# One order list for five engines rewritten, and probability transposes cut from 128 to 113 rows

## The diff under test

The list is rewritten from its first to its last entry; each step only stands elsewhere. The beginning and the end of the list, and the two code edits:

```diff
 SCHEDULE = """
-load_xf:0:0 load_xf:0:1 load_w:0:0 load_w:0:1 load_w:0:7 zero_ffn:0:0 gn_square:0:0 gn_sums:0:0 load_w:0:2 masks:0:0
-zero_prob:0:0 group_mean:0:0 gn_stat:0:0 gn_square:0:1 gn_sums:0:1 zero_e2:0:0 gn_moments:0:0 gn_stat:0:1
-gn_moments:0:1 gn_rstd:0:0 gn_center:0:0 q_bias:0:0 gn_rstd:0:1 gn_scale:0:0 k_bias:0:0 qkv:0:0 gn_center:0:1 qkv:0:1
-v_bias:0:0 q_out:0:0 load_xf:1:0 qkv:0:2 load_xt:0:0 load_w:0:3 gn_scale:0:1 qkv:0:3 k_out:0:0 qkv:0:4 load_w:0:4
...
-z_rstd:3:3 gather:3:2 z:3:5 z_sq:3:4 combine:3:3 z_rstd:3:4 turn_g:4:0 gather:3:3 turn_h:4:0 turn_h:4:1 z_sq:3:5 z:4:0
-combine:3:4 h_out:4:0 z_rstd:3:5 gather:3:4 h_out:4:1 combine:3:5 g_out:4:0 gather:3:5 store_out:3:0 fold:4:0 z_sq:4:0
-z_rstd:4:0 base:4:0 combine:4:0 finish:4:0 store_out:4:0
+load_xf:0:0 load_xf:0:1 load_w:0:0 masks:0:0 load_w:0:1 tail_masks:0:0 group_mean:0:0 zero_e2:0:0 gn_square:0:0
+load_w:0:7 gn_sums:0:0 zero_prob:0:0 gn_stat:0:0 gn_moments:0:0 gn_square:0:1 gn_sums:0:1 gn_rstd:0:0 gn_center:0:0
+gn_stat:0:1 gn_scale:0:0 gn_moments:0:1 q_bias:0:0 v_bias:0:0 qkv:0:0 gn_rstd:0:1 gn_center:0:1 k_bias:0:0 qkv:0:1
+load_xf:1:0 q_out:0:0 load_w:0:2 qkv:0:2 q_out:0:1 zero_ffn:0:0 gn_scale:0:1 qkv:0:3 load_xt:0:0 k_out:0:0 load_w:0:3
...
+z_sq:3:2 be2_sum:3:1 turn_h:4:0 turn_h:4:1 z:3:4 z_rstd:3:2 z_sq:3:3 acc_start:3:1 combine:3:2 z_rstd:3:3 gather:3:2
+combine:3:3 z_sq:3:4 z:3:5 h_out:4:0 z_rstd:3:4 gather:3:3 turn_g:4:0 combine:3:4 z:4:0 z_sq:3:5 h_out:4:1 z_rstd:3:5
+gather:3:4 g_out:4:0 combine:3:5 fold:4:0 z_sq:4:0 gather:3:5 z_rstd:4:0 store_out:3:0 base:4:0 combine:4:0 finish:4:0
+store_out:4:0
 """.split()
...
+QROWS = HALF + N        # 64 + 49 = 113
...
-        prob_t = sb("prob_t", [P, 2, HEADS // 2, P])
+        prob_t = sb("prob_t", [P, 2, HEADS // 2, QROWS])
...
-                        mm = pe.transpose(to[:, j * P:(j + 1) * P],
-                                          prob[:, p % 2, heads, :].rearrange("p h n -> p (h n)"), ident[:, :])
+                        mm = pe.transpose(to[:, j * QROWS:(j + 1) * QROWS],
+                                          prob[0:QROWS, p % 2, heads, :].rearrange("p h n -> p (h n)"), ident[0:QROWS, 0:QROWS])
...
-                                   bank(s, "turn_probs", i), ACT.Copy).then_inc(prob_t_ready.sem, 1)
+                                   bank(s, "turn_probs", i)[:, 0:4 * QROWS], ACT.Copy).then_inc(prob_t_ready.sem, 1)
```

More of the change, by code:

```diff
@@ L136 @@
[L136 to L189, removed]
-attend:3:0 scale_probs:3:2 h_out:0:4 attend:3:1 out_hi:3:0 v1:2:1 out_hi:3:1 out_lo:3:0 ln2_norm:1:0 out_lo:3:1
@@ L196 @@
-gather:0:0 combine:0:1 project:3:2 gather:0:1 z_sq:0:2 project:3:3 p1_out:2:0 h1:1:0 z_rstd:0:2 ln1_rstd:3:1
-combine:0:2 be2_sum:0:1 attend1:2:0 h1_sq:1:0 ln1_shift:3:1 residual:3:2 attend1:2:1 ln1_norm:3:1 h1_rstd:1:0
-residual:3:3 z:0:3 ln1_rstd:3:2 h1_scale:1:0 sum1:2:0 ln1_rstd:3:3 acc_start:0:1 turn_xn1:3:0 ln1_shift:3:2 t2:2:0
-gather:0:2 turn_xn1:3:1 z:0:4 xn1_out:3:0 t2:2:1 z_sq:0:3 ln1_shift:3:3 store_t2:2:0 ln1_norm:3:2 z_rstd:0:3
-ln1_norm:3:3 h1:1:1 combine:0:3 z_sq:0:4 xn1_lo:3:0 xn1_out:3:1 turn_xn1:3:2 z_rstd:0:4 turn_xn1:3:3 z:0:5 xn1_out:3:2
@@ L201 @@
-xn1_lo:3:1 gather:0:3 xn1_out:3:3 xn1_lo:3:2 h1_sq:1:1 xn1_lo:3:3 load_t2:2:0 combine:0:4 u:3:0 h1_rstd:1:1 z_sq:0:5
-gather:0:4 h1:1:2 h1_scale:1:1 u_out:3:0 z_rstd:0:5 u:3:1 combine:0:5 h1:1:3 gather:0:5 u_out:3:1 ln2_stats:2:0
-h1_sq:1:2 h1:1:4 store_out:0:0 h1_sq:1:3 h1_rstd:1:2 ln2_rstd:2:0 score1:3:0 h1_sq:1:4 h1_rstd:1:3 h1_scale:1:2
-gate:1:0 mask1:3:0 h1_scale:1:3 ln2_shift:2:0 v1:3:0 shift1:3:0 ln2_norm:2:0 h1_rstd:1:4 h1:1:5 exp1:3:0 base:2:0
-h1_scale:1:4 sum1:3:0 turn_p1:3:0 gate_copy:1:0 h1_sq:1:5 v1:3:1 gate_weights:1:0 v1_out:3:0 h1_rstd:1:5 p1_out:3:0
@@ L206 @@
-turn_h:1:0 v1_out:3:1 turn_h:1:1 gate_exp:1:0 h1_scale:1:5 attend1:3:0 h_out:1:0 turn_h:1:2 turn_h:1:3 h_out:1:1
-t2:3:0 turn_h:1:4 h_out:1:2 turn_h:1:5 turn_g:1:0 h_out:1:3 attend1:3:1 h_out:1:4 turn_h:1:6 h_out:1:5 t2:3:1
-turn_xf:2:0 turn_xf:2:1 xf_hi:2:0 z:1:0 store_t2:3:0 xf_hi:2:1 xf_lo:2:0 g_out:1:0 xf_lo:2:1 h_out:1:6 turn_h:1:7
-z_sq:1:0 be2_sum:1:0 be2_sum:1:1 h1:2:0 h_out:1:7 z_rstd:1:0 h1:2:1 combine:1:0 load_t2:3:0 h1_sq:2:0 acc_start:1:0
-h1_rstd:2:0 z:1:1 acc_start:1:1 h1_sq:2:1 gather:1:0 h1_scale:2:0 z:1:2 h1_rstd:2:1 z_sq:1:1 ln2_stats:3:0 z:1:3
@@ L211 @@
-z_sq:1:2 ln2_rstd:3:0 h1_scale:2:1 z_rstd:1:1 ln2_shift:3:0 ln2_norm:3:0 z_rstd:1:2 h1:2:2 combine:1:1 gather:1:1
-h1:2:3 combine:1:2 h1_sq:2:2 gather:1:2 z_sq:1:3 h1:2:4 h1_sq:2:3 z_rstd:1:3 gate:2:0 h1_rstd:2:2 combine:1:3
-h1_sq:2:4 h1_rstd:2:3 h1_scale:2:2 turn_xf:3:0 gate_copy:2:0 h1_rstd:2:4 h1:2:5 h1_scale:2:3 gather:1:3 h1_scale:2:4
-turn_xf:3:1 turn_h:2:0 xf_hi:3:0 turn_h:2:1 xf_hi:3:1 xf_lo:3:0 z:1:4 h1_sq:2:5 xf_lo:3:1 gate_weights:2:0
-gate_exp:2:0 h1_rstd:2:5 gate:3:0 h1_scale:2:5 z_sq:1:4 turn_h:2:2 gate_copy:3:0 z:1:5 h_out:2:0 z_rstd:1:4 h_out:2:1
@@ new lines @@
+qkv:0:4 zero_v:0:0 k_out:0:1 qkv:0:5 gn_sums:1:0 q_out:0:2 load_w:0:4 qkv:0:6 q_out:0:3 gn_square:1:0 qkv:0:7
+k_out:0:2 v_bias_out:0:0 scores:0:0 k_out:0:3 proj_bias:0:0 load_w:0:5 residual_bias:0:0 add_rpb:0:0 row_max:0:0
+proj_hi:0:0 scores:0:1 load_w:0:6 proj_lo:0:0 shift:0:0 gn_stat:1:0 add_rpb:0:1 gn_moments:1:0 scores:0:2 exp:0:0
+row_max:0:1 m_product:0:0 sum_probs:0:0 shift:0:1 y_product:0:0 m_hi:0:0 add_rpb:0:2 scale_probs:0:0 exp:0:1
+row_max:0:2 scores:0:3 y_hi:0:0 sum_probs:0:1 shift:0:2 turn_probs:0:0 turn_probs:0:1 probs_out:0:0 v:0:0 add_rpb:0:3
@@ new lines @@
+probs_out:0:1 scale_probs:0:1 exp:0:2 gn_center:1:0 m_lo:0:0 load_xf:2:0 gn_rstd:1:0 turn_probs:0:2 row_max:0:3 v:0:1
+probs_out:0:2 be2_hi:0:0 b1_center:0:0 v_place:0:0 y_lo:0:0 v_place:0:1 shift:0:3 w1_center:0:0 turn_probs:0:3
+probs_out:0:3 attend:0:0 gn_scale:1:0 out_hi:0:0 attend:0:1 w1_off:0:0 out_hi:0:1 exp:0:3 out_lo:0:0 qkv:1:0
+sum_probs:0:2 gn_square:2:0 project:0:0 sum_probs:0:3 q_out:1:0 scale_probs:0:2 qkv:1:1 out_lo:0:1 residual:0:0
+scale_probs:0:3 turn_probs:0:4 q_out:1:1 project:0:1 probs_out:0:4 gn_sums:2:0 turn_probs:0:5 ln1_rstd:0:0
@@ new lines @@
+turn_probs:0:6 probs_out:0:5 b1_off:0:0 turn_probs:0:7 probs_out:0:6 residual:0:1 gn_stat:2:0 probs_out:0:7 attend:0:2
+attend:0:3 out_hi:0:2 gn_moments:2:0 qkv:1:2 out_hi:0:3 ln1_rstd:0:1 out_lo:0:2 w1_center:0:1 project:0:2 k_out:1:0
+qkv:1:3 gn_center:2:0 w1_off:0:1 out_lo:0:3 v:1:0 load_xf:3:0 ln1_shift:0:0 residual:0:2 k_out:1:1 gn_rstd:2:0
+b2_center:0:0 project:0:3 ln1_shift:0:1 ln1_norm:0:0 residual:0:3 scores:1:0 load_xt:1:0 ln1_norm:0:1 v:1:1
+v_place:1:0 ln1_rstd:0:2 add_rpb:1:0 ln1_rstd:0:3 b2_off:0:0 scores:1:1 v_place:1:1 row_max:1:0 turn_xn1:0:0
@@ new lines @@
+turn_xn1:0:1 w1_sums:0:0 ln1_shift:0:2 add_rpb:1:1 shift:1:0 ln1_norm:0:2 ln1_shift:0:3 row_max:1:1 ln1_norm:0:3
+exp:1:0 scores:1:2 gn_scale:2:0 shift:1:1 turn_xn1:0:2 xn1_out:0:0 turn_xn1:0:3 add_rpb:1:2 qkv:2:0 xn1_out:0:1
+xn1_out:0:2 xn1_lo:0:0 xn1_out:0:3 xn1_lo:0:1 residual_bias:1:0 xn1_lo:0:2 gn_square:3:0 qkv:2:1 xn1_lo:0:3
+sum_probs:1:0 b2_hi:0:0 u:0:0 b1_shift:0:0 exp:1:1 b2_lo:0:0 scale_probs:1:0 u:0:1 u_out:0:0 scores:1:3 u_out:0:1
+sum_probs:1:1 score1:0:0 q_out:2:0 q_out:2:1 add_rpb:1:3 scale_probs:1:1 turn_probs:1:0 mask1:0:0 v1:0:0 probs_out:1:0
@@ new lines @@
+be2_lo:0:0 shift1:0:0 w2_center:0:0 turn_probs:1:1 turn_probs:1:2 probs_out:1:1 row_max:1:2 turn_probs:1:3 exp1:0:0
+v1:0:1 probs_out:1:2 row_max:1:3 shift:1:2 v1_out:0:0 probs_out:1:3 gn_sums:3:0 turn_p1:0:0 v1_out:0:1 attend:1:0
+shift:1:3 attend:1:1 out_hi:1:0 gate_sums:0:0 out_hi:1:1 p1_out:0:0 qkv:2:2 out_lo:1:0 gate_shift:0:0 exp:1:2
+w2_off:0:0 sum1:0:0 project:1:0 exp:1:3 out_lo:1:1 sum_probs:1:2 qkv:2:3 k_out:2:0 residual:1:0 scale_probs:1:2
+attend1:0:0 sum_probs:1:3 attend1:0:1 k_out:2:1 project:1:1 t2:0:0 scale_probs:1:3 turn_probs:1:4 t2:0:1
@@ new lines @@
+turn_probs:1:5 probs_out:1:4 w2_center:0:1 gn_stat:3:0 ln1_rstd:1:0 store_t2:0:0 probs_out:1:5 turn_probs:1:6
+turn_probs:1:7 residual:1:1 probs_out:1:6 w2_off:0:1 scores:2:0 probs_out:1:7 attend:1:2 gn_moments:3:0 ln1_rstd:1:1
+attend:1:3 out_hi:1:2 add_rpb:2:0 w1_sums:0:1 gn_rstd:3:0 out_hi:1:3 gn_center:3:0 load_t2:0:0 out_lo:1:2 scores:2:1
+ln1_shift:1:0 ln1_shift:1:1 ln1_norm:1:0 row_max:2:0 v:2:0 ln1_norm:1:1 add_rpb:2:1 shift:2:0 out_lo:1:3 w2_center:0:2
+v:2:1 exp:2:0 b1_shift:0:1 w2_off:0:2 v_place:2:0 row_max:2:1 scores:2:2 gn_scale:3:0 shift:2:1 v_place:2:1
@@ new lines @@
+project:1:2 add_rpb:2:2 turn_xn1:1:0 turn_xn1:1:1 project:1:3 residual:1:2 exp:2:1 qkv:3:0 residual:1:3 ln1_rstd:1:2
+xn1_out:1:0 load_xt:2:0 xn1_out:1:1 qkv:3:1 ln1_shift:1:2 sum_probs:2:0 ln1_rstd:1:3 ln1_norm:1:2 scores:2:3
+ln1_shift:1:3 xn1_lo:1:0 scale_probs:2:0 ln1_norm:1:3 xn1_lo:1:1 turn_xn1:1:2 add_rpb:2:3 xn1_out:1:2 turn_xn1:1:3
+qkv:3:2 xn1_out:1:3 gate_bias:0:0 residual_bias:2:0 xn1_lo:1:2 q_out:3:0 xn1_lo:1:3 sum_probs:2:1 q_out:3:1 u:1:0
+k_out:3:0 row_max:2:2 u:1:1 scale_probs:2:1 row_max:2:3 qkv:3:3 u_out:1:0 ln2_stats:0:0 u_out:1:1 shift:2:2
```

(20 more changed lines are left out.)

57 lines of the change are left out of this document (38 added, 19 removed).

## What the kernel has to compute

```python
x = x + window_attention(group_norm(x))   # 16 heads over the 49 tokens of an image, with a bias per head
t = x as tokens
t = t + causal_attention(layer_norm(t))   # one head, also over the 49 tokens
t = t + moe(layer_norm(t))                # 4 experts, all computed, the top 2 weighted and summed

def moe(xf):
    for e in range(4):
        h = relu(layer_norm(xf @ W1[e] + b1[e]) * g1[e] + be1[e])
        z[e] = layer_norm(h @ W2[e] + b2[e]) * g2[e] + be2[e]
    return sum(weight[e] * z[e] for e in top2) + xf
```

## The kernel as it stood

| | before |
|---|---|
| time, median of 3 runs | 273.85 us (273.14 to 273.87) |
| span of the profiled execution, slowest core | 271.4 us (cores: 270.5 to 271.4) |
| TensorE matmul busy | 246.0 us (91%) |
| ScalarE busy | 203.7 us (75%) |
| VectorE busy | 191.7 us (71%) |
| GpSimd busy | 189.3 us (70%) |
| 16 DMA engines, busy | 18.3% of the span for the kernel's own transfers |

### Profiler output for the unedited kernel

How to read it: one execution, slowest core, us unless ns; L and a number is a source line. 1 busy time by engine, 2 the same in 40 slices (tenths; PEclk the granted TensorE clock), 3 DMA queues, 4 the chain that set the end, 5 groups by cost and what they waited for, 6 DMA issues and landing times. The chain is left out here.

```text
span 271.4 us, 6799 instructions; the slowest of 8 cores (270.5 to 271.4 us)
## 1 busy us (share of the span) xinstructions
PE 246.0 (91%) x2278; PEld 202.7 (75%) x2278; DVE 191.7 (71%) x511; ACT 203.7 (75%) x538; POOL 189.3 (70%) x200
## 2 busy tenths in 40 slices
...
GB/s 129 159 260 235 1 123 196 2 120 2 0 30 93 1 62 0 2 4 0 123 57 2 2 4 1 98 80 0 58 64 1 0 2 58 21 2 27 32 2 63
DMA packets 12877, 14.38 MB, mean 53 GB/s; under 512 B 1786, under 2 KB 11976, under 8 KB 12844
## 3 DMA queue, kind: packets, MB, share of 16 engines
q1 hardware_dynamic: 12844, 13.95, 18.3%
...
...
## 5 line engine op out<-in xcount | busy, mean ns | idle before, releaser
L1081 PE MATMUL ring_ps<-w,h 128*128 128x256 f32 x192 | 45.3, 379 | 0.0
L2044 POOL TENSOR_TENSOR acc<-acc,tmp 128x256 f32<-128x256 f32 x48 | 35.0, 730 | 7.5 <-issue 1.8
L1081 PEld LDWEIGHTS ring_ps<-w,h 128*128 128x128 f32 x192 | 36.4, 190 | 5.1
L1977 POOL TENSOR_TENSOR logit<-logit,lmax 128x784 f32<-128x784 f32 x16 | 25.3, 1586 | 10.0 <-DVE lmax L1633 10.0
L1984 POOL TENSOR_TENSOR prob<-prob,rden 128x784 f32<-128x784 f32 x16 | 27.8, 1741 | 6.4 <-DVE rden L1642 6.4
L1889 POOL TENSOR_TENSOR z_r<-z_ss,minus_half 128x2 f32<-128x2 f32 (+1 forms) x25 | 17.4, 696 | 19.3 <-ACT z_sq_out L1397 19.2
L1397 ACT ACTIVATE z_sq_out<-ring_ps,root_eps 128x256 bf16<-128x256 f32 x48 | 22.3, 473 | 10.9 <-PE ring_ps L1081 10.0
L844 PE MATMUL ring_ps<-xn,wqkv 128*128 128x392 f32 (+2 forms) x80 | 27.1, 489 | 1.9 <-DVE xn L1612 1.9
L1855 DVE TENSOR_TENSOR z_s<-z_r,g_w 128x2 f32<-128x2 f32 x24 | 7.9, 328 | 27.9 <-POOL z_r L1889 22.4
L1340 ACT ACTIVATE h_sq_out<-ring_ps,root_eps 128x256 bf16<-128x256 f32 x48 | 22.6, 486 | 4.2 <-PE ring_ps L773 3.7
L1889 POOL TENSOR_TENSOR h_r<-h_ss,minus_half 128x2 f32<-128x2 f32 (+1 forms) x25 | 17.4, 698 | 8.9 <-ACT h_sq_out L1340 8.9
...
## 6 DMA issues: line engine op xcount, KB each, us to landing
...
```

What stands on the lines that cost most here:

```text
L1081: mm = pe.matmul(to[:, e * C:(e + 1) * C], h[:, row, tok], w2[:, row, :], start=False, stop=(e == 1 and c == CC - 1))
L1977: pool.tensor_tensor(logit[:, p % 2, :, :], logit[:, p % 2, :, :], lmax[:, p % 2, :].unsqueeze(2).to_broadcast([P, HEADS, N]), ALU.subtrac ...
L2044: pool.tensor_tensor(mine, mine, tmp[:, n % SLOTS, :], ALU.add).then_inc(combined.sem, 1)
```

## On the chip

Change in run time: +1.7%.

The kernel after the change takes 278.22 us (median of 4 runs, 277.94 to 280.02), the one before 273.86 us in the same session (4 runs, 273.14 to 275.19). The ratio is 1.0166, with a 95% interval of 1.0141 to 1.0190: slower by 1.7%, some 4.4 us.

A forecast was written before the change was run, and what follows sets the result against it. The prediction took TensorE to bound the kernel wherever it is fed. Its gains, 1.3 + 1.2 + 2 + 0.3, about 4.8 us, gave 269.0 us, range 265.0 to 273.0, with chance 0.78 of faster by over 0.3%.

The forecast's parts named there:

- a new order removes no arithmetic, so it can pay only in those gaps: Whole kernel: gains only within about 25 us without a matmul: 8.75 in 0 to 20, 3.64 in 20 to 40, about 8 at the end.
- The start: First projection: moments ahead of six images' sums, centring and scaling right behind, let it begin at about 8.4, not 9.91; 1.3 us.
- The transposes: 128 transposes, 16.8 us on TensorE: cutting 128 to 113 rows saves about 9 ns each, 1.2 us, at most 2.0.
- The middle: 20 to 100 us: small VectorE operations kept clear of GpSimd's adds feed TensorE sooner; 2 of some 8 idle us regained.
- the tail: Last 12 us: GpSimd keeps nearly the same order, its last adds and powers back to back; 0.3 us gained.
- The way to the other side: Behind 100 us: six reordered ring banks make TensorE wait for evictions, 7 us of new waits, 276 us; chance of slower 0.12.

## Review

### Why the prediction was wrong

The prediction was 269.0 us, faster; the measured time is 278.2 against 273.9 us, slower by 1.7%.

**The main cause.** In places where the new order leaves TensorE sparse, the granted clock falls to one half, 1.2 GHz, for 3.4 to 6.8 us, on a different set of the eight cores in each execution; the slowest core sets the time. In the profiled execution six cores lost the clock between 23 and 34 us and reached the second block's projections at 42.2 to 44.7 us; the two that kept it got there at 38.9 us, the kernel before at 40.4 on average. The half clock took 1.4 to 3.1 us of this. Another 0.6 to 1.2 us went to a small VectorE operation that now stood behind GpSimd's work, and some 2 us on two of the six to a VectorE operation on the projection's weights, `proj_lo`, that stood behind GpSimd's adds ahead of the third scores. The slowest core had no such stall of `proj_lo`; it lost the clock a second time, at 86 us, and took 233.3 instead of 230.4 us from the second block to the end. By the 230.4 us that the rest takes at full clock the two that kept it early would have ended at 269.3 us, an estimate, under the 270.5 to 271.4 of before; they lost it once as well, at 82 us, and ended at 270.9 and 271.1.

Three results bear this out, core by core. With a copy that the new list had moved to the start put back in its old place, two cores of one execution kept the clock and ended at 266.7 and 267.4 us, while the six that lost it ended at 271.0 to 274.1. With thirteen idle matmuls in the sparse places, the five cores that kept the clock ended at 268.5 to 271.0 us, the three others at 273.0 to 275.0 (two of these had the stall of `proj_lo` as well). With seventeen, and the copy and `proj_lo` moved back, all eight kept the clock in every filled place and all eight lost it in the next unfilled one, at 36 to 44 us. Not all is the clock: with the old order ahead of the second block and the new one behind it, the two cores that kept the clock ended at 273.4 and 274.6 us, held up by VectorE's waits for GpSimd.

**The step that failed first:** "a new order removes no arithmetic, so it can pay only in those gaps". That took TensorE's own time as given. But the order decides where the gaps lie, and where it moved them the clock fell. Before, a value product of 2 us stood between the first and the second scores of the first block, and the longest wait in 20 to 45 us was 1.2 us. After, waits of 1.8 and 0.8 us follow each other between scores of 0.9 us, and the products that had filled the stretch run in a bunch behind it, on six cores at first at half speed: eight matmuls of a weight product took 3.78 instead of 1.99 us. Such a loss appeared nowhere in the sum.

**The start, 1.3 us by an earlier first projection (8.4 instead of 9.9 us).** The mechanism was right, its size was not, and something in its way was missed. The new list also moves a copy of 128 x 128 elements on VectorE (a constant for the tail) to 3.5 us, under GpSimd's fills. It took 2.96 us there, 0.23 us in its old place, and the first projection came at 10.13 to 10.15 us on all cores, against 9.52 on average before. With that copy and the two small sums that feed it put back, it came at 8.95 on average, 0.6 us earlier than before and not 1.3 (the 9.9 was that of one late core), and the loss fell from 1.7% to 0.8%. So the copy is worth about 2.2 us (0.0166 less 0.0084, of 274), the second cause of the outcome. The prediction had read that VectorE's small product waits behind GpSimd's adds, but did not look for what the new list puts under GpSimd's fills. The Trainium skill, page "SBUF — State Buffer", section "Who interferes with whom", says that a VectorE copy can use a port pair that it shares with GpSimd and that whoever holds it blocks the other entirely; this trace agrees, with 2.96 against 0.23 us, and shows the copy held until the third fill in a row was done.

**The transposes, 1.2 us.** The size in TensorE's records was right, the place on the path was wrong. With the cut to 113 rows alone, the 128 transposes fell from 16.8 to 15.3 us and the time stayed (ratio 1.0001, 0.9974 to 1.0027). The prediction called TensorE the bound wherever it is fed and booked the saving in full; what was saved came back as waiting: TensorE was busy 245.1 instead of 246.1 us, the mean of the cores, in the same span.

**The middle, 2 us of idle time regained in 20 to 100 us.** On cores that kept the clock, with the copy out of the way, the second block's projections began at 36.4 and 36.9 instead of 40.4 us on average: 3.5 to 4.0 us, of which the start is 1.0 us at most, so some 3 us were regained, all between 9 and 36 us. From there to the end both orders need about 230.4 us on cores that keep the clock, so behind 36 us nothing is won. That a gain of this size came out at all is luck, as the reason given, small products kept clear of GpSimd's adds, did not hold: the small product z_s rose from 328 to 389 ns. With the old order ahead of the second block and the new one behind it, the kernel is slower by 0.6% (0.3 to 0.9), from the clock at 57 and 83 us and, on two cores, from one operation of 3.2 us behind GpSimd's adds. Nothing was gained in the tail (0.3 us booked): the cores' 230.4 us include it.

**The way to the other side** that the prediction named, waits for evictions of PSUM banks behind 100 us, was not it: the loss stands before 45 us on most cores, and from the second block on four of them need 230.4 us, as before.

**What stays open.** In no kernel with the new order did all eight cores keep the clock, so it is not shown that the time itself then falls below 273.9 us; it is shown only core by core. Why one core loses the clock and its neighbour, with the same records up to there, doesn't, is not settled, and how sparse a stretch is does not settle it alone: in 30 to 40 us the kernel before is busy only 7.2 to 7.8 of 10 us and keeps full clock on all eight cores, while the kernel after is busy 7.4 of 10 us in 20 to 30 us on the two cores that kept it and 7.5 on four that lost it. The old order is not safe either: with the 113 rows alone one core of eight lost the clock at 23.8 us. Where `proj_lo` (the low part of the projection's weights) stood 2.3 to 3.3 us behind GpSimd and the third scores waited with it, 7 of 7 cores lost the clock, without it 8 of 17; but on three of the seven the clock fell before that wait began, and with that stall removed, five of eight still lost it early. So the long wait is not shown to be what takes it.
